# A two-stage graph network: x1, y1, the relu of h2 and the store of x1 take other places in the first stage's orders

## The edit

On ScalarE, x1 (`normalized`) moves up behind the first exp, the second exp ahead of the copy of k, the copy of y1 ahead of the third exp, and the strided relu of h2 with the store of x1 to the iteration's end. On TensorE, the product y1 (`first_layer_y`) moves from ahead of P times v to behind the last transposes of P, ahead of h2 and v. `USES` stays as it is: the place four ahead of "y1" is "k".

```diff
 # TensorE
                     if holds(it, 2):
                         transposes_of_p(it, j, 3)
+                    if holds(it, 3):
+                        first_layer_y(it, j)
                     if holds(it, 4):
                         second_layer_h(it, j)
                     if holds(it, 0):
...
-                    if holds(it, 3):
-                        first_layer_y(it, j)
                     if holds(it, 2):
                         probs_times_v(it, j)
 # ScalarE
                             exps(it, j, 0)
+                    if holds(it, 3):
+                        normalized(it, j)
                     if holds(it, 0):
                         copy_of_q(it, j)
                     if holds(it, 2):
                         copies_of_pt(it, j, 2)
+                    if holds(it, 1):
+                        if not (isinstance(it, int) and it == 1):
+                            exps(it, j, 1)
                     if holds(it, 0):
                         copy_of_k(it, j)
                     if holds(it, 1):
                         if isinstance(it, int) and it == 1:
                             exps(it, j, 0)
-                        exps(it, j, 1)
+                            exps(it, j, 1)
                     if holds(it, 2):
                         copies_of_pt(it, j, 3)
                     if holds(it, 3):
-                        normalized(it, j)
+                        copy_of_y1(it, j)
                     if holds(it, 1):
                         exps(it, j, 2)
+                    if holds(it, 2):
+                        copy_of_ot(it, j)
+                    if holds(it, 1):
+                        exps(it, j, 3)
                     if holds(it, 4):
                         relu_of_h2(it, j)
                         store_x1(it, j)
-                    if holds(it, 3):
-                        copy_of_y1(it, j)
-                    if holds(it, 1):
-                        exps(it, j, 3)
-                    if holds(it, 2):
-                        copy_of_ot(it, j)
```

## The computation

```python
q, k, v = split(x @ W)                        # 4 heads of 32
attn = softmax(q @ k.T / sqrt(32) + mask)     # mask: -inf where adj == 0
x1 = layernorm(x + attn @ v)
h1 = relu(adj @ (x1 @ Wg0 + bg0))             # the kernel: y1 = adj x1, h1 = y1 Wg0 + bias
h2 = relu(adj @ (h1 @ Wg1 + bg1))             # the kernel: y2 = adj h1, h2 = y2 Wg1 + bias
for p in 1..4:  h2[p-1::p] = lstm_p(windows of p nodes of h2)
out = layernorm(x1 + h2)
```

## The kernel as it stood

| what | value |
|---|---|
| time, median of 3 (lowest to highest) | 542.81 us (539.24 to 542.85) |
| profiled execution: its time, its span | 546.07 us, 544.2 us |
| busy over the whole span | TensorE 86%, VectorE 78%, ScalarE 69%, GpSimd 22% |
| one iteration of the first stage (95.26 to 108.95 us) | 13.69 us, TensorE clock 1.00 |

### One profiled run, no edit

How to read it: one execution, slowest core, us unless ns; L and a number is a source line. 1 busy time by engine, 2 the same in 40 slices (tenths; PEclk the granted TensorE clock), 3 DMA queues, 4 the chain that set the end, 5 groups by cost and what they waited for, 6 DMA issues and landing times.

```text
span 544.2 us, 10897 instructions
## 1 busy us (share of the span) xinstructions
PE 470.2 (86%) x3629; PEld 390.2 (72%) x3644; DVE 424.1 (78%) x1016; ACT 375.3 (69%) x763; POOL 122.2 (22%) x171
## 2 busy tenths in 40 slices
PE   5597888888888888798999999989999899999781
PEld 2366766666666777564889958889678897779781
DVE  2687888888888888765787889967799766998675
ACT  2255777777777777766676686768876778767774
POOL 2633333333333332021000020400102100203004
PEclk9798999999999999899899999989999989999895
DMA  5410211111111111110000000000100001000012
GB/s 141 154 40 21 62 60 58 59 58 58 58 58 59 62 43 47 45 40 1 0 2 1 1 1 1 2 1 27 51 0 0 0 0 77 0 0 0 0 77 78
DMA packets 10834, 19.66 MB, mean 36 GB/s; under 512 B 1584, under 2 KB 2480, under 8 KB 10800
## 3 DMA queue, kind: packets, MB, share of 16 engines
q1 hardware_dynamic: 8496, 15.03, 8.7%
q10 hardware_dynamic: 2304, 4.20, 2.0%
HBM read 10.83 MB, written 4.19 MB: 28 GB/s over the span
## 4 chain that ended last, share of the span: by engine, by line
PE 38%; DVE 26%; ACT 21%; issue 10%; POOL 2%; ACTq 2%; DMA 1%; DVEq 0%; POOLq 0%; SPq 0%
PE psum L999 13%; PE psum L1001 8%; ACT k_or_gates L906 7%; PE psum L339 3%; PE psum L350 3%; PE psum L269 3%; ACT x L519 3%; ACT out_sb L1098 3%; DVE mx L621 3%; DVE sc L627 2%; DVE fc L927 2%; DVE cell L930 2%; DVE st L689 2%; ACT tanh_c L913 2%; PE psum L1017 2%
## 5 line engine op out<-in xcount | busy, mean ns | idle before, releaser
L906 ACT ACTIVATE k_or_gates<-psum,b_lstm 128x256 f32<-128x256 f32 (+2 forms) x312 | 151.2, 559 | 25.9 <-PE psum L1001 14.2
L999 PE MATMUL psum<-h_split,w_hi 128*128 128x256 f32 (+2 forms) x576 | 145.1, 318 | 13.1 <-ACT k_or_gates L906 10.5
L999 PEld LDWEIGHTS psum<-h_split,w_hi 128*128 128x128 f32 x576 | 103.8, 199 | 18.7 <-ACT k_or_gates L906 12.5
L1001 PE MATMUL psum<-h_step_split,w_hi 128*128 128x256 f32 (+2 forms) x384 | 93.4, 315 | 3.8 <-DVE h_step_split L957 3.5
L999 PE MATMUL psum<-h_split,w_lo 128*128 128x256 f32 (+2 forms) x288 | 89.5, 316 | 0.0
L913 ACT ACTIVATE tanh_c<-cell 128x512 f32<-128x512 f32 (+2 forms) x88 | 45.2, 513 | 50.8 <-DVE cell L930 33.3
L1001 PEld LDWEIGHTS psum<-h_step_split,w_hi 128*128 128x128 f32 x384 | 65.6, 188 | 9.0 <-DVE h_step_split L957 4.6
L1001 PE MATMUL psum<-h_step_split,w_lo 128*128 128x256 f32 (+2 forms) x192 | 58.6, 312 | 0.0
L999 PEld LDWEIGHTS psum<-h_split,w_lo 128*128 128x128 f32 x288 | 57.5, 200 | 1.5 <-issue 0.2
L471 ACT ACTIVATE pt<-psum 128x512 f32<-128x512 f32 x64 | 37.7, 595 | 29.5 <-PE psum L257 29.5
L464 ACT ACTIVATE pr<-sc 128x512 f32<-128x512 f32 x64 | 40.3, 630 | 16.4 <-DVE sc L627 16.4
(11 more groups left out here) (93 smaller groups left out, 865.4 us busy)
## 6 DMA issues: line engine op xcount, KB each, us to landing
xt<-x_cols SPq DMA_DIRECT2D x16, 256.0 KB, 2.8
xr<-x_rows SPq DMA_DIRECT2D x16, 256.0 KB, 2.8
x_rows<-x ACTq DMA_DIRECT2D x16, 256.0 KB, 2.7
out<-out_sb SPq DMA_DIRECT2D x6, 512.0 KB, 2.6
out<-out_sb SPq DMA_DIRECT2D x4, 256.0 KB, 2.0
w_raw<-w_ih SPq DMA_DIRECT2D x3, 256.0 KB, 3.6
w_raw<-w_hh SPq DMA_DIRECT2D x3, 256.0 KB, 3.8
w_in<-w_ih SPq DMA_DIRECT2D x1, 256.0 KB, 3.8
```

The costliest lines, as they stand in the source:

```text
L906: nc.scalar.activation(gates[c][:, gate, 0:n], psum[:, BANK[c][gate], 0:n], ACT.Tanh if gate == GATE_G else ACT.Sigmoid, bias=b_lstm[:, p ...
L999: return nc.tensor.matmul(shaped(bank, slot)[:, batches], weights, h_view(h_split[c][:, x_part], slot)[:, batches], **flags)
L1001: return nc.tensor.matmul(bank, weights, h_step_split[c][:, x_part, 0:n], **flags)
```

## Expected

In-order waits of three busy engines were taken to bound the first stage, VectorE closing the loop. Each iteration gains 1.6 us, 1.8 with the attention rows; 12 x 1.8 = 21 us on 542.8 gives 563 us, between 552 and 571.

## Measured

New time over old: 1.069, so slower.

The changed kernel takes 581.58 us (median of 4 runs, 579.81 to 583.15); the kernel before took 542.58 (median of 4). The ratio is 1.069, with a 95% interval of 1.0645 to 1.0741: 7% slower, about twice the loss that was forecast. The wait came where it was forecast; how much it cost did not.

The account below looks back on a forecast made before the run.

Parts of the forecast that it names:

- the loss that was forecast: First stage: 12 iterations of 1.8 us each, 21 us on 542.8; slower by over 1% had chance 0.85.
- what y1 waits for: TensorE, first stage: y1's product waits for k's copy, done at 114.8, so starts at about 114.9 instead of 115.31.
- where it would hurt: VectorE, first stage: h2 comes late, and the next bias of h1 starts at 120.2 instead of 118.61.
- the old idle time ahead of the bias of h1: VectorE's 1.78 us wait on TensorE per iteration; the forecast had it eaten and 1.6 us added.
- VectorE's step on the attention rows: First stage: its bank waits for v's copy, making the added 1.6 us an iteration 1.8.
- the wait for h2: VectorE, first stage: done with its third shift at 113.71, it waits some 3.4 us for h2, ending near 117.1.
- the forecast's 13.69 + 1.8: First stage: the 13.69 us iteration of before plus the 1.8 us the change was forecast to add.
- The sum of 21 us: First stage: the forecast's total added time, 12 iterations of 1.8 us.
- what stays out of it: End of ScalarE's iteration: the strided relu was forecast to fit beside the rest; no added time was given for it.
- The other side: First stage: if k's copy does not end y1's wait, y1 starts near 112.9 and the time is about 538 us.
- the 0.4 less that was hoped for: First stage, if k's copy does not end y1's wait: h1 comes some 0.4 us earlier in each iteration.
- the forecast's 112.9: TensorE, first stage: y1's start, near 112.9 us, if k's copy does not end its wait.
- the second stage: The part of the kernel after the first stage; the forecast said it doesn't change.

## Review

### Why the prediction had the direction right and the size wrong

The prediction was 563 us, between 552 and 571, with 0.85 for slower; the kernel takes 581.6 us.

**The main cause.** On TensorE the change puts y1's product ahead of h2 and v, while y1's PSUM bank is the one that k used and ScalarE still copies k late. TensorE, working in its fixed order, idles 3.25 us an iteration for that copy, and h2 and v stand behind. VectorE then waits 4.77 us for h2, and an iteration takes 17.04 us instead of 13.68, 1.54 us of it through the lower clock behind the wait. With k's copy alone moved ahead of x1, the changed kernel took 547.5 us; with y1 alone put back to its old place on TensorE, 538.9 us; the kernel before took 544.8 beside them. The first takes away all but 2.7 us of the loss, the second all of it.

**Right: what y1 waits for.** The forecast had k copied at 114.2 when the first exp is at 110.64, 3.56 us behind it, and y1 at 4.26 us; measured were 3.55 and 4.18 us. The spacing of ScalarE's pieces in the trace of before was enough for that, together with a look at which use frees which bank.

**Right: where it would hurt.** The forecast said that h2 would come too late for VectorE and that the old idle time ahead of the bias of h1 would be eaten. After the change that bias follows the copy of v without a wait, and VectorE's step on the attention rows, whose delay the forecast put at 0.2 us, waited 0.27 us.

**Wrong: the size of the wait for h2.** The step that failed is the wait of VectorE for h2: the forecast had h2 end near 117.1 us and VectorE wait some 3.4 us, and it waited 4.77. The sum added durations of before (1.16 us for y1, about 1.1 for h2), which were measured at a granted clock of 1.00. But the same forecast left TensorE without work from the end of the fourth transposes, at about 111.5, to 114.9, and never asked what clock the products behind that would get. They got 0.54: y1 took 2.08 us and h2 1.76, together 0.92 + 0.63 = 1.55 us more. With h2's product computed a second time inside the wait, so that TensorE was idle 1.77 us at a stretch and not 3.25, the clock was 1.00 in most iterations, y1 took 1.13 us, VectorE waited 3.23 us and an iteration took 15.50 us: nearly the forecast's 13.69 + 1.8. An iteration in which the clock stayed at 1.00 without the added product, in the run with the relu of h2 and the store back in the middle, took 15.37 us. So of the 3.36 us an iteration, 15.50 - 13.68 = 1.82 us are put down to the order and 17.04 - 15.50 = 1.54 us to the clock; over twelve iterations 21.8 and 18.5 us. The sum of 21 us was the first term alone.

**Right: what stays out of it.** The forecast held the strided relu and the store at the iteration's end for harmless. With both put back in the middle the kernel took 581.2 us, no different.

**The other side.** The case named for a faster kernel was that k's copy doesn't end y1's wait, at 538 us. With k copied early the kernel took 547.5 us, 0.6% slower than before (0.3 to 0.9%): y1 could start 1.86 us behind the transposes, but h2, which VectorE needs first, still came behind it, 1.76 us late. An iteration took 14.03 us, 0.35 longer than before, and not the 0.4 less that was hoped for. This is not quite the case that was named: with x1 behind the copy of k, y1 started 115.69 - 112.91 = 2.78 us after the first exp, where the forecast's 112.9 is 2.26 us after it. What an iteration takes with y1 at 2.26 wasn't run.

**Not foreseen: the ScalarE half is good.** With ScalarE's new order and TensorE's old one the kernel took 538.9 us, 1.0% faster than before (0.7 to 1.3%). In an iteration x1 is ready in time, and y1 follows v without the 1.48 us that TensorE waited for x1 before; but an iteration of 13.50 us instead of 13.68 is the smaller part of it. Of the 6.8 us between the two profiled spans 5.05 come behind the first stage's last residual addition. There the kernel before waited 2.77 us for x1 and ran the next 4.69 us at a clock of 0.64; with x1 early the wait was 0.99 us and the clock 1.00. The forecast held that the second stage, which begins in that drain, doesn't change; in the changed kernel too, what comes behind the last addition took 3.6 us less than before. How the 5.05 us divide, and which of the moved ScalarE pieces brings how much, wasn't tried.

### What to carry to other kernels

Before a product is moved up in an engine's fixed order, look at everything it waits for: its operand may be early, and its PSUM bank may still be unread, so the bank's last reader has to move up too. What stands behind a piece that waits, waits with it; put first the product whose reader is needed first. And a forecast that leaves TensorE idle longer than it was can't simply carry over durations measured at the full clock: with 1.48 us of idle ahead of y1 in the kernel before y1 took 1.16 us, with 3.25 us it took 2.08.

### What the runs showed of the hardware that was not expected

In the changed kernel's iteration TensorE idled 3.25 us and ran the next 3.66 us at a granted clock of 0.54, in an iteration that is otherwise at 1.00; over 50 to 255 us the clock was 0.90. More work can make such a kernel faster: one product too many in each iteration took it from 581.6 to 567.0 us.

The length of a wait alone did not settle it. With the relu and the store put back in the middle, y1 and h2 ran at full speed behind an idle stretch of 3.42 us (1.16 and 1.02 us, clock 1.00). With k copied early TensorE was idle 1.73 to 1.99 us ahead of y1. In most iterations both products ran at full speed, but behind a wait of 1.98 us h2 took 1.71 us instead of 1.02, with a clock of 0.72 in the window from y1's start to h2's end, and that iteration was 137.89 - 122.80 = 15.09 us long instead of 14.03. With y1 back in its old place, h2 took 1.90 us behind a wait of 1.84, at a clock of 0.55, and 1.12 us behind most waits of 1.83 to 1.93. What decides this in one iteration and not in the next, the runs here don't show.
